# Another order of the work around TensorE in a two-layer gated cross-attention block

**Trace summary.** One profiled execution on the slowest core, in us unless ns is written; L12 is line 12 of the kernel. 1 busy time (PEld: TensorE's weight loads), 2 busy tenths in 40 slices (PEclk: granted clock), 3 DMA queues, 4 the chain that ended last, 5 costly groups with the idle time before them and its releaser, 6 DMA issues.

```text
span 1071.5 us, 15741 instructions
## 1 busy us (share of the span) xinstructions
PE 991.5 (93%) x5042; PEld 834.4 (78%) x5042; DVE 622.5 (58%) x1102; ACT 430.5 (40%) x1128; POOL 492.5 (46%) x460
## 2 busy tenths in 40 slices
PE   9997797989998999899989998999899988999998
PEld 8886676867886888688868886888678866788886
DVE  4786844456535663566347643765275938556564
ACT  5653523333343433343334332534252426265740
POOL 4365173245523652366225622563255425288640
PEclk9999898989998999899989998999899989899999
DMA  7033165446544654456444754375437524300002
GB/s 273 21 118 148 68 246 216 177 177 228 214 176 176 224 217 176 176 193 247 176 176 159 267 191 176 132 271 199 179 113 289 208 101 177 118 20 2 1 1 79
DMA packets 50101, 174.29 MB, mean 163 GB/s; under 512 B 6800, under 2 KB 7056, under 8 KB 49040
## 3 DMA queue, kind: packets, MB, share of 16 engines
q1 hardware_dynamic: 49056, 172.50, 43.1%
q10 hardware_dynamic: 1008, 1.32, 0.4%
HBM read 162.26 MB, written 11.53 MB: 162 GB/s over the span
## 4 chain that ended last, share of the span: by engine, by line
PE 57%; issue 16%; DVE 10%; POOL 10%; DMA 5%; ACT 1%; SPq 0%; POOLq 0%; DVEq 0%; ACTq 0%
PE bank L1820 16%; PE bank L1994 9%; PE bank L1836 9%; PE bank L1887 7%; PE bank L1871 4%; DMA ring<-combined 4%; POOL wvo L557 3%; PE bank L1796 3%; PE bank L1851 3%; DVE prob L1306 2%; POOL bm L611 2%; POOL wkq L593 2%; PE bank L2018 2%; PE bank L1862 1%; DVE rinv L1293 1%
## 5 line engine op out<-in xcount | busy, mean ns | idle before, releaser
L1820 PE MATMUL bank<-ring,wkq 128*128 128x512 f32 x648 | 168.0, 405 | 42.2 <-DMA ring<-combined 42.2
L1887 PE MATMUL bank<-wvo,ao 128*128 128x512 f32 x768 | 181.7, 394 | 6.8 <-DVE acc L1321 5.4
L1820 PEld LDWEIGHTS bank<-ring,wkq 128*128 128x128 f32 x648 | 122.9, 194 | 70.7 <-DMA ring<-combined 45.7
L1836 PE MATMUL bank<-wvo,ct 128*128 128x512 f32 x768 | 177.8, 391 | 0.0
L1887 PEld LDWEIGHTS bank<-wvo,ao 128*128 128x128 f32 x768 | 144.2, 190 | 36.8 <-issue 7.4
L557 POOL TENSOR_TENSOR wvo<-stage,wvo 128x512 fp32r<-128x512 f32 x64 | 82.4, 1310 | 196.1 <-ACT wvo L824 196.1
L1836 PEld LDWEIGHTS bank<-wvo,ct 128*128 128x128 f32 x768 | 143.6, 188 | 29.3
L866 ACT ACTIVATE prob<-prob,nmax 128x128 f32<-128x128 f32 x256 | 99.5, 392 | 92.5 <-DVE nmax L1295 91.8
L1343 DVE TENSOR_TENSOR qt<-bank,qt 128x512 f32<-128x512 f32 x98 | 66.5, 690 | 110.3 <-PE bank L1820 108.5
L1321 DVE SCALAR_TENSOR_TENSOR acc<-bank,tg,acc 128x512 f32<-128x512 f32 x128 | 93.0, 746 | 36.0 <-PE bank L1887 35.8
L1312 DVE TENSOR_TENSOR ao<-bank,ao 128x512 fp32r<-128x512 f32 x64 | 43.3, 689 | 118.2 <-ACT ao L872 118.1
(11 more groups left out here) (187 smaller groups left out, 1616.3 us busy)
## 6 DMA issues: line engine op xcount, KB each, us to landing
ring<-combined SPq DMA_DIRECT2D x216, 512.0 KB, 6.4
stage<-in_w SPq DMA_DIRECT2D x63, 512.0 KB, 3.4
combined<-work SPq DMA_DIRECT2D x16, 512.0 KB, 3.1
xraw<-in_x SPq DMA_DIRECT2D x2, 1024.0 KB, 11.1
bias<-in_bias SPq DMA_DIRECT2D x8, 256.0 KB, 2.6
cs<-in_ctx SPq DMA_DIRECT2D x1, 2048.0 KB, 7.6
out<-acc SPq DMA_DIRECT2D x8, 256.0 KB, 2.0
craw<-in_ctx ACTq DMA_DIRECT2D x4, 256.0 KB, 5.6
```

What stands on the lines that cost most here:

```text
L1820: mm = pe.matmul(bank[b][:, :], wkq[:, FACTOR[p], w, c, :], right(s), start=(c == 0 and w + s == 0), stop=(c == 1 and w == 1))
L1836: mm = pe.matmul(bank[un_of[m][u] % RING][:, :], ct[:, i, c, b * P:(b + 1) * P], wvo[:, j, c, :], start=(c == 0 and i + j == 0), stop=(c = ...
L1887: mm = pe.matmul(bank[to][:, :], ao[:, h, p, b * P:(b + 1) * P], wvo[:, j, 2 * pair + h, :], start=(h == 0 and p + j == 0), stop=(h == 1 a ...
```

**Starting point.**

| | before |
|---|---|
| time, median of 3 (lowest, highest) | 1074.07 us (1072.44, 1074.32) |
| profiled execution: its time / its span | 1073.3 / 1071.5 us |
| busy: TensorE, DVE, ScalarE, GpSimd | 991.5, 622.5, 430.5, 492.5 us |
| granted TensorE clock, mean | 0.965 of full |
| TensorE waits that ended with DVE's scaled probabilities (L1862) | 12.6 us in 8, longest 3.0 |
| TensorE waits that ended with wt_a's low parts (L1994) | 2.0 us in 1 |
| 260 to 370 us: TensorE busy, clock | 103.30 of 110 us, 0.97 |
| 370 to 480 us: TensorE busy, clock | 103.33 of 110 us, 0.97 |
| 40 to 80 us | 40.00 of 40 us, 1.00 |
| 80 to 120 us | 26.63 of 40 us, 0.87 |
| 120 to 160 us | 38.04 of 40 us, 0.96 |
| 160 to 200 us | 34.41 of 40 us, 0.91 |
| 910 to 960 us | 46.54 of 50 us, 0.93 |
| first group's output products wait for acc (from 106.1 us) | 5.37 us |
| a head's 16 products of probabilities and values at full clock (at 244.91 us) | 1.95 us |

**Reference program.**

```python
h_q = (x @ w_q.T).reshape(b, lq, H, DH)
h_k = (key_value_states @ w_k.T).reshape(b, lk, H, DH)
h_v = (key_value_states @ w_v.T).reshape(b, lk, H, DH)
score = jnp.einsum('bqhd,bkhd->bhqk', h_q, h_k) + position_bias[None]
score = jax.nn.softmax(jnp.where(m, score, -jnp.inf), axis=-1)
attn = jnp.einsum('bhqk,bkhd->bqhd', jnp.where(m, score, 0.0), h_v).reshape(b, lq, H * DH)
return hidden_states + attn @ w_out.T
```

**Modification.** In the loop, SyncE issues the fetches of N4's second piece and T2's second piece (those of the third set of seven products) ahead of a load of weights that waits for low parts. GpSimd makes the last head's bias mask ahead of the low parts of o2 and o3, and before the low parts of the sums; ScalarE makes the factors' high parts ahead of the exponentials. In group 0 six of the ten sums over context move from DVE to GpSimd, T3 is made second, and puts, loads and low parts are put in another order; the fetches for group 1 come ahead of a load. In the last group and after it, the splits of the key weights come earlier, and roots and norms of the key tiles are taken among the output products.

```diff
--- before.py
+++ after.py
@@ -62,6 +62,9 @@
+MAKING = (["T1", "T3", "T2", "N4"], ["T1", "T2", "N4", "T3"])
@@ -384,7 +387,7 @@
 
                 def put(z, i, w):
 
-                    t = ("T1", "T2", "N4", "T3")[i]
+                    t = MAKING[z][i]
                     sp.wait_ge(s_comb_lo, 4 * z + i + 1)
                     for c in range(2):
                         sp.dma_start(combined[z, TS.index(t), c, :, :, :], work[w][:, c, :, :].bitcast(fp32)).then_inc(s_cin[4 * z + i], 16)
@@ -435,30 +438,30 @@
                 sp.wait_ge(s_plain_lo, 6)
                 load(0, "o0", 1)
                 put(0, 0, 0)
+                put(0, 1, 2)
+                put(0, 2, 1)
+                put(0, 3, 3)
                 sp.wait_ge(s_vo_lo, 6)
                 load(0, "o2", 1)
-                put(0, 1, 1)
-                put(0, 2, 3)
-                put(0, 3, 2)
-                sp.wait_ge(s_vo_lo, 8)
-                load(1, "q0", 1)
                 sp.wait_ge(s_plain_lo, 8)
                 load(1, "k0", 0)
                 put(1, 0, 2)
+                put(1, 1, 3)
+                sp.wait_ge(s_vo_lo, 8)
+                load(1, "q0", 1)
+                put(1, 2, 2)
                 sp.wait_ge(s_plain_lo, 10)
                 load(1, "v0", 0)
-                put(1, 1, 3)
-                put(1, 2, 2)
                 put(1, 3, 3)
                 sp.wait_ge(s_bm, GH)
                 bias_in(1)
-                sp.wait_ge(s_vo_lo, 10)
-                load(1, "v2", 0)
                 sp.wait_ge(s_plain, plain_at["q3b"])
                 for i in range(B):
                     sp.wait_ge(s_cin[i], 48)
                 for t, c in (("T2", 0), ("T2", 1), ("T3", 0), ("T3", 1), ("T1", 0), ("T1", 1), ("N4", 0)):
                     fetch(1, t, c)
+                sp.wait_ge(s_vo_lo, 10)
+                load(1, "v2", 0)
                 sp.dma_start(rb[:, :], a["rb"].partition_broadcast(P)).then_inc(s_small, 16)
                 sp.dma_start(emap_i[:, :], a["emap"].partition_broadcast(P)).then_inc(s_small, 16)
                 sp.dma_start(experts8[:, :], a["consts"][ROUT * ROUT:].partition_broadcast(P)).then_inc(s_small, 16)
@@ -490,12 +493,13 @@
                     else:
                         sp.wait_ge(s_flo, 3 * prods(g, 2) + 3)
                         load(g + 1, "k0", 0)
+                    last_piece(prods(g, 2), 1)
+                    if not last:
+                        second_piece(prods(g, 2), 0)
                     sp.wait_ge(s_vo_lo, vo_done(g, "loop", "o1"))
                     load(g, "o2", 1)
-                    last_piece(prods(g, 2), 1)
                     if last:
                         return
-                    second_piece(prods(g, 2), 0)
                     other_pieces(prods(g, 2), 0)
                     sp.wait_ge(s_flo, 3 * prods(g, 3) + 3)
                     load(g + 1, "v0", 0)
@@ -557,7 +561,7 @@
                     pool.tensor_tensor(wvo[:, 1, h, :], stage[:, vo_stage(g, m, c)[0], :], wvo[:, 0, h, :].bitcast(fp32),
                                        ALU.subtract).then_inc(s_vo_lo, 1)
 
-                def factors(g, j):
+                def factor_sums(g, j):
 
                     n = prods(g, j)
                     slot, count = factor_stage(g, j)
@@ -582,6 +586,12 @@
                     free("P3")
                     pool.wait_ge(s_fsum, 4 * n + 3)
                     pool.tensor_tensor(s4, a12, s2, ALU.subtract).then_inc(s_fsum, 1)
+
+                def factors_lo(g, j):
+
+                    n = prods(g, j)
+                    slot, count = factor_stage(g, j)
+                    row1, a22 = stage[:, 2 * slot + 1, :], stage[:, 2 * slot, 256:512]
                     pool.wait_ge(s_fhi, 3 * n + 1)
                     pool.tensor_tensor(wkq[:, 0:2, 1, :, :].rearrange("p k c d -> p k (c d)"), row1.rearrange("p (k n) -> p k n", k=2),
                                        wkq[:, 0:2, 0, :, :].rearrange("p k c d -> p k (c d)").bitcast(fp32),
@@ -589,16 +599,35 @@
                     pool.wait_ge(s_fhi, 3 * n + 2)
                     pool.tensor_tensor(wkq[:, 2, 1, :, :].rearrange("p c d -> p (c d)"), a22,
                                        wkq[:, 2, 0, :, :].rearrange("p c d -> p (c d)").bitcast(fp32), ALU.subtract).then_inc(s_flo, 1)
+
+                def sums_lo(g, j):
+
+                    n = prods(g, j)
                     pool.wait_ge(s_fhi, 3 * n + 3)
                     pool.tensor_tensor(wkq[:, 3:7, 1, :, :].rearrange("p k c d -> p k (c d)"),
                                        wkq_raw[:, 3:7, 1, :, :].rearrange("p k c d -> p k (c d)"),
                                        wkq[:, 3:7, 0, :, :].rearrange("p k c d -> p k (c d)").bitcast(fp32),
                                        ALU.subtract).then_inc(s_flo, 1)
 
+                def factors(g, j):
+                    factor_sums(g, j)
+                    factors_lo(g, j)
+                    sums_lo(g, j)
+
+                def combine(k, dst, one, other, op):
+
+                    if k in (2, 5):
+                        pool.wait_ge(s_g, 5 + k)
+                    pool.tensor_tensor(dst, one, other, op).then_inc(s_g, 1)
+
                 def combined_lo(z, i, w, src=None):
 
                     pool.wait_ge(s_comb_hi, 4 * z + i + 1)
-                    pool.wait_ge(s_comb, 10 * z + (4, 6, 7, 10)[i])
+
+                    if z == 1:
+                        pool.wait_ge(s_comb, 4 + (4, 6, 7, 10)[i])
+                    elif i != 1:
+                        pool.wait_ge(s_comb, (1, None, 3, 4)[i])
                     pool.tensor_tensor(work[w][:, :, 1, :], work_raw[w][:, :, 1, :] if src is None else src,
                                        work[w][:, :, 0, :].bitcast(fp32), ALU.subtract).then_inc(s_comb_lo, 1)
 
@@ -628,31 +657,43 @@
                 plain_lo(2)
                 plain_lo(3)
                 biasmask(0, 0)
+                high = lambda i, s: c_block(i, s)[:, 0, :, :].bitcast(fp32)
+                low = lambda i, s: c_block(i, s)[:, 1, :, :].bitcast(fp32)
+                t1, t3, tmp = work_raw[0][:, :, 1, :], work_raw[2][:, :, 1, :], spare[:, :, :]
+
+                pool.wait_ge(s_xT, B)
+                combine(0, t1, high(0, 1), high(0, 0), ALU.subtract)
+                combine(1, tmp, low(0, 1), low(0, 0), ALU.subtract)
+                combine(2, t1, t1, tmp, ALU.add)
                 plain_lo(4)
 
-                pool.wait_ge(s_p, 2)
+                pool.wait_ge(s_h, B)
+                combine(3, t3, high(1, 1), high(0, 1), ALU.subtract)
+                pool.wait_ge(s_g, 8)
+                combine(4, tmp, low(1, 1), low(0, 1), ALU.subtract)
+                combine(5, t3, t3, tmp, ALU.add)
+                biasmask(0, 1)
                 plain_lo(5)
                 combined_lo(0, 0, 0)
-                biasmask(0, 1)
-                plain_lo(6)
+                combined_lo(0, 1, 2)
+                combined_lo(0, 2, 1)
+                combined_lo(0, 3, 3)
                 vo_lo(0, "first", "o0")
                 vo_lo(0, "first", "o1")
-                combined_lo(0, 1, 1)
+                plain_lo(6)
+                biasmask(0, 2)
                 plain_lo(7)
-                combined_lo(0, 2, 3)
-                combined_lo(0, 3, 2)
-                biasmask(0, 2)
+                combined_lo(1, 0, 2)
+                combined_lo(1, 1, 3)
                 vo_lo(0, "first", "o2")
                 vo_lo(0, "first", "o3")
+                combined_lo(1, 2, 2, spare[:, :, :])
                 plain_lo(8)
-                combined_lo(1, 0, 2)
                 plain_lo(9)
-                combined_lo(1, 1, 3)
+                combined_lo(1, 3, 3)
                 biasmask(0, 3)
-                combined_lo(1, 2, 2, spare[:, :, :])
                 vo_lo(0, "first", "w0")
                 vo_lo(0, "first", "w1")
-                combined_lo(1, 3, 3)
                 factors(1, 0)
 
                 def body(g, last=False):
@@ -666,25 +707,30 @@
                     vo_lo(g, "loop", "o1")
                     biasmask(g, 2)
                     if not last:
-                        factors(g, 3)
+                        factor_sums(g, 3)
+                        factors_lo(g, 3)
+                    biasmask(g, 3)
+                    if not last:
+                        sums_lo(g, 3)
+                    else:
+                        for c in range(KC):
+                            split_lo("key", c)
                     vo_lo(g, "loop", "o2")
                     vo_lo(g, "loop", "o3")
-                    biasmask(g, 3)
                     if not last:
                         vo_lo(g, "loop", "w0")
                         vo_lo(g, "loop", "w1")
                         factors(g, 4)
 
+                def split_lo(n, c):
+
+                    raw, hi, lo = wchunk(n, c)
+                    pool.wait_ge(s_thi[n], c + 1)
+                    pool.tensor_tensor(lo, raw, hi.bitcast(fp32), ALU.subtract).then_inc(s_tlo[n], 1)
+
```

(145 more changed lines are left out.)

**Estimate beforehand.** TensorE was taken to bound the kernel, busy 991.5 of 1071.5 us, with only idle time and slow stretches to win. Gains of 59 (loop), 16 (group 0) and 3 (last group) make 78 us: 997 us, between 984 and 1014.

**Effect.** Faster: a run takes 6.0% less time than it did.

| | before | after |
|---|---|---|
| time, median (lowest, highest), 4 runs each | 1074.19 us (1072.44, 1077.47) | 1010.22 us (1007.27, 1011.01) |
| ratio | | 0.9396, 95% interval 0.9367 to 0.9425 |
| profiled span | 1071.5 us | 1009.2 us |
| busy: TensorE, DVE, ScalarE, GpSimd | 991.5, 622.5, 430.5, 492.5 us | 973.9, 654.8, 436.0, 512.6 us |
| granted TensorE clock, mean | 0.965 | 0.988 |

The kernel is 6.0% faster.

A forecast was written before the change was run, and what follows sets the result against it.

The forecast's parts named there:

- Main cause: Groups 1 to 7, before P4: issuing the fetch ahead of the load removes 5.24 us and 1.9 us of slow products.
- The last mask, moved ahead of two low parts (2.56 us), ends the 1.23 us before the transposes: Loop, last head of a group: making its mask earlier on GpSimd removes TensorE's 1.23 us wait before the transposes.
- GpSimd, ScalarE and DVE have slack there: Groups 1 to 7: the three other engines have room for the reordered work; no cost was put on it.
- The sum: Groups 1 to 7: fetch wait, slow products and mask wait together give 8.4 us a group, 59 in seven groups.
- Group 0: Group 0 and its handover: earlier fetches end the 5.03 us wait and part of acc's 5.37; 16 us taken.
- The last group and the second layer: End of the kernel: the last group's longer wait for the probabilities and 2.0 us for wt_a give 3 us.
- The way to the other side: New group 0 waits cost 20 us, late low parts over 8 us a group: about 1080 us; chance of slower 0.02.

**Why the prediction was right, and where its terms were off.**

The forecast was 997 us (984 to 1014), and 1010.22 us was measured: the direction and the range held, and the gain of 78 us came out as 64 us by the times, 62.3 us of span.

**Main cause, right.** The forecast said that SyncE's fetch of a block for product P4 stood behind a load that waited for GpSimd, that this cost TensorE 5.24 us a group, and about 1.9 us more in slow products behind the pause, and that the fetch would land in time if it were issued first. In the changed kernel TensorE waits for none of these fetches, where it had waited 42.2 us. With these fetches alone moved ahead the kernel took 1020.3 us (1074.78 before); with everything but this move it took 1064.5 us. So 54 of the 64 us are this move, from either side. A group's period fell by 7.6 us with the fetches alone (109.18 to 101.61), where 7.1 were forecast. TensorE's granted clock rose from 0.965 to 0.988, with the fetches alone as with the whole change.

**The step that failed: "The last mask, moved ahead of two low parts (2.56 us), ends the 1.23 us before the transposes", and "GpSimd, ScalarE and DVE have slack there".** The 1.23 us did go. But the early mask (2.40 us on GpSimd) and the sums' low part fell on the softmax of the head before (head 2's), and two of DVE's operations on 128x4 values stood still until GpSimd's instruction was over: the negated row maximum (nmax) took 1.75 us instead of 0.17, and the reciprocals of the row sums times anykey (rinv) 2.02 instead of 0.16. Head 2's transposes then waited 2.45 us in each of groups 1 to 6, and in three of the six the scores behind them ran slowly as well (about 2.9 to 3.2 us instead of 1.95). The sum took 8.4 us off a group; the period fell from 109.18 to 103.79 us, by 5.4. So the edits beside the fetches, put at a gain of 1.23 us a group, were a loss of 2.2.

With GpSimd merely held back until DVE had scaled head 2's probabilities, same work in the same order, the kernel took 987.58 us and the period was 99.92 us, 9.3 us below the old one: the edits beside the fetches do pay, 1.7 us a group (101.61 to 99.92), if GpSimd keeps off that softmax. With the mask and ScalarE's high parts back in their old places the kernel took 998.54 us, 11.7 us less than the change as made. Both runs take the mask and other work out of DVE's way together. An estimate from the rows puts it like this: from the start of head 2's scores to the scaled probabilities the changed kernel takes 13.3 us and the one with GpSimd held back 9.0; 1.4 of the 4.3 us are lost up to the last reciprocal, under the mask, and 2.9 behind it, under the low parts of sums and outputs. No run takes these two apart. Busy shares of 40 to 58% over the run (ScalarE 40, GpSimd 46, DVE 58) had suggested room that two engines could not use at once.

**Group 0, 16 us forecast, 13.25 measured.** The wait of 5.03 us for the first fetches and most of the waits between 80 and 160 us went; the 5.37 us for acc fell to 1.55. Part of this gain is given back between 40 and 80 us, where TensorE was busy 40.00 of 40 us before and 33.90 after, at clock 0.87. DVE operations are drawn out in this part too. The timeline of the changed kernel, DVE, GpSimd (two low parts of combined blocks) and TensorE:

```profile
64.42 2.10 DVE L1349 TENSOR_TENSOR rinv<-rinv,anykey 128x4 f32<-128x4 f32 x1
66.56 2.79 DVE L1351 TENSOR_TENSOR prob<-prob,rinv 128x512 f32<-128x512 f32 x1
```

```profile
63.71 5.09 POOL L631 TENSOR_TENSOR work<-work_raw,work 128x1024 fp32r<-128x1024 f32 x2
```

```profile
69.40 1.12 PE L1917 MATMUL bank<-ident,prob 128*128 128x128 f32 x4 [4.17 <-DVE prob L1351]
```

The transposes waited 4.17 us. That the same collision costs TensorE its time here is read from these rows; no run took it apart.

**The last group and the second layer, 3 us forecast, 8.63 measured.** The 2.03 us for the key weights' low parts went, as forecast. The 2.99 us for head 3's probabilities hardly did (2.58 us are left). What the forecast left out were the 2.46 us before the second layer's first transposes, which went, and the slow products behind each pause: the 12 key products at 911.43 us took 4.11 us and now take 3.01. These make up 8.63 us only in part (2.0 + 0.4 + 2.5 + 1.1 = 6.0); the other 2.6 us are not assigned. No run changed this part alone. With the fetches alone it is 1.9 us shorter than before (184.97 against 186.87 us), the 12 key products at 3.01 us included, so 6.7 of the 8.63 us come with the other edits. The same split in group 0: with the fetches alone the time up to head 0's scores of group 1 grew from 171.63 to 174.25 us, and with everything but the fetches in the loop it was 156.53; there the whole gain comes from the other edits.

**The way to the other side** was named as late low parts that open new waits in the loop. New waits did open, but from GpSimd's work running beside DVE's and not from its being late, and at 3.9 us a group (103.79 against 99.92 us with GpSimd held back) instead of over 8.

**What to carry to other kernels.**

In a queue that keeps its order, put a transfer that is ready and wanted ahead of one that waits for another engine: here two fetches issued ahead of a load gave 54 of 64 us. Before you move GpSimd's work earlier, look at what DVE does in the stretch it will land on: here a DVE operation with two SBUF inputs (0.16 us alone) took 2.02 us beside it, and a tensor_scalar on 128x4 values (0.17 us alone) 1.75 us, and one wait that held GpSimd back gained 22.6 us. The sign was DVE's busy time, which rose from 622.5 to 654.8 us with six instructions fewer.

**What the runs showed of the hardware that was not expected.**

- DVE's operation on 128x4 values took up to 2.40 us (nmax: 0.170 shortest, 0.503 median, 2.398 longest of 64 after; 0.170, 0.171 and 2.272 before, so such meetings were there already, but rarer); in group 1 it ended at 214.67 us, as the GpSimd instruction beside it did (214.65). The reciprocal, of the same size, never took over 0.18 us. The profile books this as busy time of DVE, not as a wait.
- One pause of 5.24 us in every 109 cost about 7.5 us: head 2's scores of groups 1 and 2 start 109.11 us apart before and 101.64 us with the fetches alone. Most of the other 2.2 us is slow work around the pause: the 16 products behind it took 3.16 us instead of 1.95, and from 218 to 230 us the granted clock was 0.72.
- Holding GpSimd back by one wait made the kernel 2.2% faster (0.9185 against 0.9396 of the time before).
